# Recurrent attention block: stages moved within the steps

### Which function is being tuned?

```python
xn = layernorm(x)
# attention: qkv = heads(xn) @ Wqkv + bqkv
att = einsum('bhqe,bhke->bhqk', q, k) / sqrt(8)
att = softmax(att * tril(ones, k=-1))      # masked scores are 0 and stay in the softmax
s = (einsum('bhqk,bhke->bhqe', att, v) -> (b, c, 128)) @ Wr + br
# FFN: the input is clipped to +-448 and rounded to float8_e4m3fn, then one product
g = silu(fp8(clip(xn / input_scale)) @ (weight_fp8 * weight_scale) + bias)
out = x + s * g
```

### What was edited?

The work and the instructions on the data stay the same; only the places of stages in the order change.

```diff
-DIAG_GAP = (1, 4)
+DIAG_GAP = (1, 3)
...
-PV_AT = (7, 10, 15, 19, 22, 26, 28, 29, 35, 38, 40, 42)
+PV_AT = (7, 11, 15, 19, 23, 27, 30, 31, 35, 38, 40, 40)
...
-PREPARE = {"norm": 0, "fill xt": 3, "read xt": 4, "scan": 8, "fill q": 12, "read q": 13, "mid q": 13, "low q": 15,
-           "fill k": 16, "read k": 19, "mid k": 19, "low k": 21, "split": 23, "scale": 22, "fill v": NAU + 4,
-           "read v": NAU + 5, "fill suf": NAU + 18, "read suf": NAU + 19}
-FFN = {"halve": 25, "near": 26, "far": 29, "fill ffn": NAU + 20, "read ffn": NAU + 21, "tanh": NAU + 23,
-       "gate": NAU + 28}
-FINISH = {"divide": NAU + 5, "times": NAU + 17, "fill ot": NAU + 23, "read ot": NAU + 24, "fill y": NAU + 26,
-          "read y": NAU + 27, "add": NAU + 27, "store": NAU + 33}
-AT = {"max 0": 1, "fill out 0": 6, "read out 0": 7, "fill rows 0": 9, "read rows 0": 10, "v": 23,
-      "fill rows 1": 29, "read rows 1": 30, "fill out 1": 32, "read out 1": 33, "weight 0": 7, "weight 1": 34,
-      "parts 0": 1, "parts 1": 26, "load 1": 2, "load 0": 31}
+PREPARE = {'norm': 1, 'fill xt': 4, 'read xt': 3, 'scan': 10, 'fill q': 12, 'read q': 13, 'mid q': 13, 'low q': 16, 'fill k': 16, 'read k': 18, 'mid k': 16, 'low k': 25, 'split': 13, 'scale': 26, 'fill v': 42, 'read v': 42, 'fill suf': 57, 'read suf': 58}
+FFN = {'halve': 20, 'near': 27, 'far': 28, 'fill ffn': 61, 'read ffn': 61, 'tanh': 62, 'gate': 63}
+FINISH = {'divide': 48, 'times': 55, 'fill ot': 64, 'read ot': 63, 'fill y': 66, 'read y': 66, 'add': 66, 'store': 65}
+AT = {'max 0': 2, 'fill out 0': 6, 'read out 0': 7, 'fill rows 0': 9, 'read rows 0': 8, 'v': 19, 'fill rows 1': 32, 'read rows 1': 31, 'fill out 1': 33, 'read out 1': 32, 'weight 0': 8, 'weight 1': 30, 'parts 0': 3, 'parts 1': 26, 'load 1': 0, 'load 0': 36}
```

### What does the profiler show before the change?

How to read it: one execution, slowest core, us unless ns; L and a number is a source line. 1 busy time by engine, 2 the same in 40 slices (tenths; PEclk the granted TensorE clock), 3 DMA queues, 4 the chain that set the end, 5 groups by cost and what they waited for, 6 DMA issues and landing times.

```text
span 598.6 us, 12883 instructions
## 1 busy us (share of the span) xinstructions
PE 529.5 (88%) x4066; PEld 242.3 (40%) x4066; DVE 478.3 (80%) x862; ACT 453.3 (76%) x950; POOL 336.5 (56%) x688
## 2 busy tenths in 40 slices
PE   2267999999999999989898999989999999989984
PEld 1152434443444444543444434543444434433332
DVE  5878897879878897889887988879877999788433
ACT  1423798799878898779877898778877888778871
POOL 4523485267736684467747485467746455554641
PEclk9776799999999999999999999999999999999999
DMA  4583142021602051032501143031601202010000
GB/s 175 138 257 83 39 159 81 2 81 50 192 2 63 20 191 50 2 98 88 153 2 59 42 160 81 2 98 40 201 2 43 58 11 72 3 59 2 3 19 37
DMA packets 41300, 43.70 MB, mean 73 GB/s; under 512 B 2064, under 2 KB 39440, under 8 KB 41232
## 3 DMA queue, kind: packets, MB, share of 16 engines
q1 hardware_dynamic: 40944, 42.34, 23.2%
q10 hardware_dynamic: 288, 0.53, 0.2%
HBM read 21.50 MB, written 20.97 MB: 71 GB/s over the span
## 4 chain that ended last, share of the span: by engine, by line
PE 59%; DVE 19%; issue 9%; ACT 6%; POOL 5%; DMA 1%; ACTq 0%; POOLq 0%; DVEq 0%
PE pv_ps L841 16%; PE st_ps L822 16%; PE s_ps L808 14%; DVE tops L1032 10%; PE mix_ps L736 5%; ACT probs L685 2%; PE mix_ps L787 2%; DVE tops L1041 2%; PE mix_ps L750 2%; DVE suf_t L962 1%; PE mix_ps L781 1%; DVE scaled L1063 1%; POOL top_n L1158 1%; POOL top_r L1164 1%; ACT top_t L670 1%
## 5 line engine op out<-in xcount | busy, mean ns | idle before, releaser
L685 ACT ACTIVATE probs<-st_ps 128x512 f32<-128x512 f32 (+2 forms) x624 | 322.2, 567 | 91.9 <-PE st_ps L822 91.5
L1032 DVE TENSOR_REDUCE tops<-s_ps 128x1 f32<-128x512 f32 (+4 forms) x496 | 294.2, 632 | 60.2 <-PE s_ps L808 57.3
L808 PE MATMUL s_ps<-k_op,q_op 96*128 96x128 bf16 (+3 forms) x1152 | 231.5, 280 | 17.2 <-DVE tops L1032 9.5
L822 PE MATMUL st_ps<-q_op,k_op 128*128 128x512 bf16 (+3 forms) x768 | 228.1, 331 | 2.3 <-ACT probs L685 2.0
L1189 POOL TENSOR_SCALAR_AFFINE_SELECT probs<-probs 128x128 f32<-128x128 f32 (+2 forms) x368 | 129.1, 362 | 117.8 <-ACT probs L685 114.1
L841 PE MATMUL pv_ps<-probs,v_op 128*32 128x512 f32 (+3 forms) x1536 | 163.6, 498 | 7.0 <-ACT probs L685 4.4
L808 PEld LDWEIGHTS s_ps<-k_op,q_op 96*128 96x128 bf16 x1152 | 98.8, 99 | 73.9 <-DVE tops L1032 32.6
L822 PEld LDWEIGHTS st_ps<-q_op,k_op 128*128 128x128 bf16 x768 | 68.2, 98 | 140.6 <-ACT probs L685 105.7
L1147 POOL TENSOR_SCALAR_AFFINE_SELECT diag<-diag 128x1024 f32<-128x1024 f32 x64 | 69.7, 1090 | 29.8 <-ACT diag L656 29.8
L1041 DVE TENSOR_REDUCE tops<-diag 128x8 f32<-128x1024 f32 x64 | 77.5, 1211 | 10.8 <-POOL diag L1147 10.7
L656 ACT ACTIVATE diag<-s_ps 128x512 f32<-128x512 f32 x128 | 76.0, 594 | 10.6 <-PE s_ps L808 10.6
(11 more groups left out here) (111 smaller groups left out, 421.4 us busy)
## 6 DMA issues: line engine op xcount, KB each, us to landing
split_dram<-qk_p SPq DMA_DIRECT2D x36, 384.0 KB, 3.4
q_op<-split_dram SPq DMA_DIRECT2D x32, 288.0 KB
k_op<-split_dram SPq DMA_DIRECT2D x32, 288.0 KB
out<-y SPq DMA_DIRECT2D x8, 256.0 KB, 4.3
split_dram<-qk_p SPq DMA_DIRECT2D x6, 288.0 KB, 4.5
split_dram<-probs SPq DMA_DIRECT2D x6, 288.0 KB, 4.0
x_all<-x SPq DMA_DIRECT2D x3, 512.0 KB, 6.5
split_dram<-qk_p SPq DMA_DIRECT2D x6, 96.0 KB, 2.1
```

The costliest lines, as they stand in the source:

```text
L685: act.activation(probs[:, buffer(n, t, RING, NAU), 0:w], st_ps[:, buffer(n, t, STBANKS, NAU), 0:w], ACT.Exp, scale=SCALE)\
L808: mm = pe.matmul(s_ps[:, buffer(n, t, SBANKS, NSU), c * w:(c + 1) * w], q_op[0:MROW, t % OPS, h, P * i:P * (i + 1)], k_op[0:MROW, t % OPS, ...
L822: mm = pe.matmul(st_ps[:, buffer(n, t, STBANKS, NAU), c * nq:(c + 1) * nq], k_op[:, t % OPS, h, P * kb:P * (kb + 1)], q_op[:, t % OPS, h, ...
L1032: dve.tensor_reduce(tops[:, half, i % 4, heads[0]:heads[-1] + 1, slot], s_ps[:, buffer(n, t, SBANKS, NSU), 0:len(heads) * nk * P].rearrang ...
```

### How fast was the old version?

| what | value |
|---|---|
| time, median of 3 runs | 600.89 us (600.55 to 602.18) |
| the profiled execution's own time | 600.38 us |
| its span | 598.6 us |
| PE busy | 529.5 us, 88% |
| VectorE (DVE) busy | 478.3 us, 80% |
| ScalarE (ACT) busy | 453.3 us, 76% |
| GpSimd (POOL) busy | 336.5 us, 56% |
| chain that ended last | PE 59%, DVE 19%, issue 9%, ACT 6%, POOL 5% |

### What was predicted before the run?

TensorE was taken to bound the kernel, with only some 2 us idle a step to win. Three holes summed to 21 us at most; somewhat under a third, 6 us, was taken: 595 us, range 586 to 602 us.

### Faster or slower?

The edit saved 4.3% of the run time.

The kernel after takes 574.69 us (median of 4 runs, 574.35 to 576.25) against 600.72 us for the kernel before, measured beside it: a ratio of 0.9567, with a 95% interval of 0.9544 to 0.959. That is 26 us faster, more than four times the 6 us that were forecast, and outside the range.

What follows compares the result with a forecast made beforehand.

Steps and rivals of the forecast that it cites:

- the three holes: Recurring TensorE waits at the rows' transposes, the value projection's copy and the diagonal's masks; closing them gives 21 us at most.
- the last term of the sum: Of the 21 us at most, somewhat under a third was taken as the gain: 6 us, giving 595 us.
- The rows' transposes: At unit 29 TensorE waits for GpSimd's parts of the maxima; three units later saves at most 8.3 us over 16 steps.
- The value projection: ScalarE's late copy holds the bank; filled and read a unit earlier, it saves at most 0.95 x 7 = 6.7 us.
- The gate: GpSimd does it just ahead of the diagonal's masks; four units earlier saves at most 0.78 x 8 = 6.2 us.
- VectorE was to take most of this back: VectorE, busy 2.16 and 2.36 of 2.5 us in two windows, turns much of a closed hole into waiting for its reductions.
- Tight pairs of fill and read: Fills in or one unit from their reads add waits; the sums' transposes' wait for ScalarE's copy, 9.9 us, stays or grows.
- The time of 605 to 609 us: Tight fills and an earlier last product cost 0.5 us in 16 steps: 609 us, more likely 605; slower, chance 0.18.

### Why was the prediction wrong?

The direction was right and the three holes were where they were seen, but the size was not right. The main cause of the 26 us is that two kinds of recurring waits of TensorE in the odd steps were closed: for ScalarE's copy of the value projection (0.95 us in each of six steps), and, at the end of the steps 5 to 13, for VectorE's reductions and a product (2.1 us in each of five steps). Three moves do this: the value projection filled and read a unit or two earlier, the gate four units earlier, and the rows' and sums' transposes three units and one unit later. With these three moves alone, on the kernel before, the time was 580.85 us against 600.65 us (ratio 0.9666, 0.9627 to 0.9705): 20.1 us of the 26. With the three moves taken back out of the new order, the waits were there again: 0.57 us for the value projection's copy, and 0.53, 1.07 and 0.20 us at the end of an odd step.

The step that failed is the last term of the sum. The prediction found at most 21 us in three holes (8.3 us for the rows, 6.7 us for the value projection, 6.2 us for the gate) and then took somewhat under a third of it, 6 us, since VectorE was busy 2.16 and 2.36 of 2.5 us in two of the windows and was to become the next limit. The three moves gave 20.1 us, nearly all of it. That the 21 us came so near is in part luck, since the terms were wrong to both sides. Point by point:

- The rows' transposes, three units later, were to save at most 8.3 us, 0.52 us in each of 16 steps, by no longer waiting for GpSimd's parts of the maxima. The matmuls waited so only in the even steps, 4.0 us over eight of them, and moved alone the even steps 6, 8 and 10 became only 0.2 us shorter. The move gave 6.7 us (4.8 to 8.6) even so, but elsewhere: 1.3 us in each odd step from 5 to 13. By its trace the reason is that the read of the sums, moved with it, let VectorE do two operations while it waited for a mask instead of behind it. The size was hit by luck.
- The value projection, filled and read earlier, was to save at most 0.95 us in each of 7 odd steps. The wait stood in six. Alone it made four of the odd steps 1.1 us shorter in the profiled execution and two others 0.6 and 0.8 us, and the kernel 4.5 us faster (2.8 to 6.2). The hole was as large as read, but not in every step.
- The gate, four units earlier, was to save at most 0.78 us in each of 8 odd steps, 6.2 us. Alone it gave 6.5 us (3.8 to 9.2), and in the profiled execution 1.1 us in each odd step from 5 to 13. The mechanism was right: the first of the diagonal masks ended 1.3 us earlier in the step. Reading one window of 2.5 us undersized the hole; TensorE idled 2.1 us there in three waits, in five steps and not in eight.
- VectorE was to take most of this back. It did not. The window from 325.0 to 327.5 us, in which it was busy 2.36 us, is the one in which it catches up: up to 325.03 us it had stood idle for 2.07 us, waiting for the mask that the gate delayed. The window ahead of it shows that, with 0.46 us of VectorE (third of the busy times):

```profile
322.50:325.00 2.50, 1.83 (x15) 1.22 (x15) 0.46 (x1) 2.50 (x8) 2.50 (x4) 1.00 0.14 36
```

- Over a whole odd step VectorE was busy 28.2 of 36.4 us, so it had room. With the whole change its wait for the masked diagonal fell from 10.7 to 0.5 us, and its share of the chain from 19% to 6%. Its busy time in that step fell to 26.5 us too; 1.1 us of this is the `th` operation, 1.51 us before and 0.42 us once GpSimd's output products no longer ran beside it.
- Tight pairs of fill and read were to cost, first of all in the wait of the sums' transposes for ScalarE's copy, which was to stay or grow. For the matmuls it grew, from 4.0 to 7.4 us with the three moves alone, and fell to 2.7 us when the later products were added. The time of 605 to 609 us that such costs could have brought did not come about. An order that costs does exist, by another way: with the three moves taken back out of the new order, the kernel took 614.76 us, 13.8 us slower than before. Its trace shows the rows' transposes, with the products no longer ahead of them, waiting 1.81 us instead of 0.52 us in a step, and TensorE's clock halved behind four of these waits.

About 6 us remain that the three moves do not give. Adding the new places of the products to them brought 579.54 us against 580.85 us, a difference inside the intervals. What gives the remaining 5 us was not isolated.

### What carries over to other kernels?

- Where steps repeat, count for each wait of the matmuls themselves in which steps it stands, and add it up over those. Then ask of the engine that may become the next limit whether it is busy over the whole step or only behind a wait of its own: 2.36 of 2.5 us in one window were here 28.2 of 36.4 us in the step.
- On an engine that goes strictly in order, ask of each long product off the critical path what short operation stands behind it. Moved four units earlier, the 1.26 us gate product on GpSimd was worth 6.5 us over the kernel. And ask which of an engine's own operations could fill the time in which it waits: by the trace, two operations of VectorE put ahead of its wait gave most of another 6.7 us.
- Places in an order are coupled: independent work just ahead of a wait hides it. An order in which, among other changes, such work had been moved away was 13.8 us slower than before as long as the waiting stage and two others were not moved too, and 26 us faster with them.

### What did the runs show of the hardware?

VectorE's `th` scaling of 128x512 values took 0.42 us in its fastest instance and 1.51 us in most of those before, as in the one that started at 387.98 us, 0.06 us after the start of a GpSimd product that ran until 389.20 us. It ended 0.29 us after that product did. With the gate moved alone its median was already 0.42 us. The Trainium skill, page "SBUF — State Buffer", section "Who interferes with whom", says that VectorE in a two-port mode and GpSimd exclude each other for a whole instruction, and that the one that comes second stands still. The trace agrees: the 1.51 us are the 1.22 us that were left of the product and 0.29 us more.

TensorE's clock halved for 3.4 us shortly behind a wait of 1.81 us, in four of the seven steps that had this wait, in the kernel with the three moves taken back, and one product took 1.94 us there instead of 1.07 us. In the two of these steps that can be compared with their like, the halving cost 1.2 and 1.4 us, on top of the wait. The length of the wait did not decide it. In the kernel before, the clock stayed whole between 67 and 595 us, though TensorE once idled 1.62 us (in step 2) and once 2.15 us (in step 15). The same wait of 1.62 us in step 2 was followed by a halving in the profiled execution with the rows' and sums' transposes alone moved; that step took 35.0 us there and 33.6 us before. So was one of 1.78 us for an exponential in step 2 of the kernel after, which took 34.7 us and is slower than its counterpart. The Trainium skill, page "TensorE: Matmul & The Clock Gate", Part 1, says that the clock is set by how busy TensorE has been of late, and is 1.2 GHz when it has been idle. The trace agrees in that the half clock comes behind the waits, but the same wait did not bring it each time.
